# Five streams of expert tiles with one weight transfer each, and the results added by two column-half scatters

**Trace summary.** One profiled execution on the slowest core, in us unless ns is written; L12 is line 12 of the kernel. 1 busy time (PEld: TensorE's weight loads), 2 busy tenths in 40 slices (PEclk: granted clock), 3 DMA queues, 4 the chain that ended last, 5 costly groups with the idle time before them and its releaser, 6 DMA issues.

```text
span 1368.8 us, 22772 instructions; the slowest of 8 cores (1338.6 to 1368.8 us)
## 1 busy us (share of the span) xinstructions
PE 1216.8 (89%) x7460; PEld 639.3 (47%) x7592; DVE 631.3 (46%) x1532; ACT 587.0 (43%) x1111; POOL 252.0 (18%) x267
## 2 busy tenths in 40 slices
PE   5879999999999999998888687899999989797993
PEld 1556665444545555444444343344445545353451
DVE  4465544576667766775757453422332212121210
ACT  3675535545446646565575635311003223232321
POOL 0000000001100110110100101300024546464551
PEclk9999999999999999999999899999999999998997
DMA  8713419878799599496491033560959576968844
GB/s 255 262 48 78 93 47 143 135 153 128 129 150 172 148 144 166 109 135 158 74 185 51 32 78 139 106 149 9 356 206 320 110 192 106 326 96 214 215 76 72
DMA packets 55067, 197.28 MB, mean 144 GB/s; under 512 B 14300, under 2 KB 14684, under 8 KB 52136
## 3 DMA queue, kind: packets, MB, share of 16 engines
q0 software_dynamic: 33328, 123.16, 46.7%
q1 hardware_dynamic: 21624, 72.67, 17.6%
HBM read 318.91 MB, written 74.01 MB: 287 GB/s over the span
## 4 chain that ended last, share of the span: by engine, by line
PE 49%; DMA 22%; issue 9%; DVE 8%; ACT 7%; SPq 1%; POOL 1%; DVEq 0%; ACTq 0%; POOLq 0%
DMA out<-YB,tix 18%; PE po L1287 13%; PE sp L1273 10%; PE sp L1377 6%; PE po L1439 4%; PE po L1301 4%; PE po L1238 4%; PE po L1222 3%; PE sp L1347 2%; DMA xs<-xkv 2%; DVE st L696 2%; PE po L1361 2%; DVE st L697 1%; ACT XT L1073 1%; DVE lb L730 1%
## 5 line engine op out<-in xcount | busy, mean ns | idle before, releaser
L1287 PE MATMUL po<-XN,PT 128*128 128x512 bf16 x1042 | 246.5, 385 | 7.6 <-ACT XT L1073 5.0
L1273 PE MATMUL sp<-XT,QT 128*128 128x512 bf16 x1064 | 246.7, 382 | 3.1 <-ACT XT L1073 1.5
L1273 PEld LDWEIGHTS sp<-XT,QT 128*128 128x128 bf16 x1088 | 105.6, 99 | 124.3 <-issue 4.9
L1287 PEld LDWEIGHTS po<-XN,PT 128*128 128x128 bf16 x1088 | 104.9, 99 | 121.3 <-issue 13.7
L1347 PE MATMUL sp<-W,XTG 128*128 128x512 bf16 x604 | 144.0, 388 | 17.9 <-DMA W<-wb,widx 16.7
L1361 PE MATMUL po<-W,HT 128*128 128x512 bf16 x608 | 139.9, 379 | 6.3 <-DMA W<-wb,widx 4.1
L938 DVE COPY HT<-sp 128x1024 bf16<-128x1024 bf16 x39 | 27.0, 692 | 250.4 <-PE sp L1337 228.9
L1189 ACT ACTIVATE HS<-sp 128x512 bf16<-128x512 f32 x78 | 46.5, 597 | 186.5 <-PE sp L1347 176.2
L1377 PE MATMUL sp<-QT,WGU 128*128 128x512 bf16 x499 | 114.2, 387 | 3.5 <-DVE HB L947 2.8
L775 DVE SCALAR_TENSOR_TENSOR O<-O,corr,po 128x512 f32<-128x512 f32 x112 | 82.1, 744 | 46.4 <-PE po L1287 45.4
L1347 PEld LDWEIGHTS sp<-W,XTG 128*128 128x128 bf16 x624 | 60.4, 100 | 85.8 <-issue 23.6
(11 more groups left out here) (163 smaller groups left out, 1611.9 us busy)
## 6 DMA issues: line engine op xcount, KB each, us to landing
O<-xkv SPq DMA_DIRECT2D x48, 512.0 KB, 14.0
wb<-w1p POOLq DMA_DIRECT2D x32, 512.0 KB
wb<-w2p POOLq DMA_DIRECT2D x32, 512.0 KB
xs<-xkv SPq DMA_DIRECT2D x28, 512.0 KB, 12.1
out<-O SPq DMA_DIRECT2D x22, 512.0 KB, 9.9
xr<-xkv SPq DMA_DIRECT2D x16, 512.0 KB, 6.3
WQF<-wqt SPq DMA_DIRECT2D x8, 512.0 KB, 14.6
WKF<-wkt SPq DMA_DIRECT2D x16, 256.0 KB, 14.5
```

The source lines that it names most:

```text
L1273: mm = e.matmul(sp[j][:, h * 512:h * 512 + 512], QT[:, d * 2048 + t * 128:d * 2048 + t * 128 + 128], XT[kb % 2][:, h * 4096 + d * 512:h * ...
L1287: mm = e.matmul(ring[n % 4], PT[x % 3][:, c * 128:c * 128 + 128], XN[kb % 2][:, c * 1024 + h * 512:c * 1024 + h * 512 + 512], start=(c == ...
```

**Timings so far.**

| what | us |
|---|---|
| time, median of 3 runs | 1370.55 (1365.41 to 1371.96) |
| time of the profiled execution | 1370.56 |
| its span, the slowest core (core 6) | 1368.8 |
| spans of the 8 cores | 1338.6 to 1368.8 |

**Reference program.**

```python
x = x + attention(layernorm(x), W, b)          # x (2, 8192, 1024), causal, one head of 1024
xf = layernorm(x)                              # rows of 1024
probs = softmax(xf @ router_w)                 # 8 experts
topw, topi = top_k(probs, 2)
h = silu(einsum('nd,edf->nef', xf, w1))        # w1 (8, 1024, 1024)
ye = einsum('nef,efd->ned', h, w2)             # w2 (8, 1024, 1024)
routed = einsum('ne,ned->nd', combine, ye)     # combine: topw at the two chosen experts
shared = sigmoid(xf @ shared_gate_w) * (silu(gate) * up @ shared_down)
x = x + routed + shared
```

**Change tried.**

`STREAMS` goes from 3 to 5, streams of 8 tiles. The two weights of an expert lie side by side in DRAM and in SBUF, and one indirect DMA of 32 KB per partition (4 MB) brings both. The buffer of step s is asked for again once the second product of step s is done, for step s + 5. Two of the five buffers lie where `O[0..7]` and `O[8..15]` are, so their first load waits for those tiles' write to `out`; another needs the end of the down projection. Each result is added by two scatters of 128 rows of 2 KB, one for the left and one for the right 512 columns, each waiting for the add before of its own half.

```diff
-STREAMS = 3
+STREAMS = 5
-TILE_OF = [(s % STREAMS) * (NS // STREAMS) + s // STREAMS for s in range(NS)]
+TILE_OF = [(s % STREAMS) * -(-NS // STREAMS) + s // STREAMS for s in range(NS)]
...
-    wb1 = dram("wb1", [1024, 8192], BF16, kind="Internal")
-    wb2 = dram("wb2", [1024, 8192], BF16, kind="Internal")
+    wb = dram("wb", [1024, 16384], BF16, kind="Internal")
...
-    W1 = [at("W10", 8192, BF16, 131072), at("W11", 8192, BF16, 65536), at("W12", 8192, BF16, 163840)]
-    W2 = [at("W20", 8192, BF16, 147456), at("W21", 8192, BF16, 81920), at("W22", 8192, BF16, 180224)]
+    w_at = [131072, 65536, 0, 163840, 32768]
+    W12 = [at(f"W12{i}", 16384, BF16, w_at[i]) for i in range(STREAMS)]
+    W1, W2 = [v[:, 0:8192] for v in W12], [v[:, 8192:16384] for v in W12]
...
         def add_to_out(s):
             w.wait_ge(a_y, s + 1)
             w.wait_ge(v_cf, s + 1)
-            w.wait_ge(d_out, 16 * NT)
-            if s > 0:
-                w.wait_ge(d_sum[(s - 1) % NYB], 16 * ((s - 1) // NYB + 1))
-            e.indirect_dma_start(out, bass.IndirectOffsetOnAxis(ap=tix[:, s:s + 1], axis=0), YB[s % NYB][:], None,
-                                 compute_op=ALU.add).then_inc(d_sum[s % NYB], 16)
+            for half in range(2):
+                w.wait_ge(d_out[half], 128)
+            for h in range(2):
+                if s > 0:
+                    w.wait_ge(d_sum[h][(s - 1) % NYB], 16 * ((s - 1) // NYB + 1))
+                e.indirect_dma_start(out_halves, bass.IndirectOffsetOnAxis(ap=tix[:, 2 * s + h:2 * s + h + 1], axis=0),
+                                     YB[s % NYB][:, h * 512:h * 512 + 512], None,
+                                     compute_op=ALU.add).then_inc(d_sum[h][s % NYB], 16)
...
         w.wait_ge(d_cast, 16 * 64)
-        load_w1(0)
         w.wait_ge(s_gu, 64)
-        load_w2(0)
-        load_w1(1)
-        load_w2(1)
-        load_w1(2)
+        load_w(0)
+        load_w(1)
+        w.wait_ge(d_out[0], 128)
+        load_w(2)
         w.wait_ge(s_dp, NT)
         for s in range(3, NXG):
             gather_rows(s)
-        load_w2(2)
+        load_w(3)
+        w.wait_ge(d_out[1], 128)
+        load_w(4)
         for s in range(NS + 1):
             if s + NXG < NS:
                 gather_rows(s + NXG)
-            if s + 3 < NS:
-                w.wait_ge(s_g1, 2 * s + 2)
-                load_w1(s + 3)
-            if s >= 1 and s + 2 < NS:
-                w.wait_ge(s_g2, s)
-                load_w2(s + 2)
+            if s >= 1 and s - 1 + STREAMS < NS:
+                w.wait_ge(s_g1, 2 * s)
+                w.wait_ge(s_g2, s)
+                load_w(s - 1 + STREAMS)
             if s >= 1:
                 add_to_out(s - 1)
```

More of the change, by code:

```diff
@@ L78, in build_program @@
     rwgh = dram("rwgh", [128, 72])
-    consth = dram("consth", [128, 145])
+    consth = dram("consth", [128, 147])
     identh = dram("identh", [128, 256], BF16)
@@ L166, in build_program @@
     rwg = small("rwg", 72, BF16)
-    const = small("const", 145)
+    const = small("const", 147)
     iota8, io16, lt8 = const[:, 0:8], const[:, 8:24], const[:, 24:88]
     tile_of, pcol, trash, tokid = const[:, 88:127], const[:, 127:128], const[:, 128:129], const[:, 129:145]
+    trash_half = [const[:, 145:146], const[:, 146:147]]
     ident2 = small("ident2", 256, BF16)
@@ L192, in build_program @@
                                    enumerate(("of_tile", "n_of", "row_of", "same"))]
-    xidx, widx, tix = small("xidx", NS, U32), small("widx", NS, U32), small("tix", NS, U32)
+    xidx, widx, tix = small("xidx", NS, U32), small("widx", NS, U32), small("tix", 2 * NS, U32)
     coef = small("coef", NS)
@@ L217, in build_program @@
     d_stage = {key: S("st_%s%d" % key) for key in stage}
-    d_xr, d_wv, d_dw, d_out, d_spill, d_back = S("d_xr"), S("d_wv"), S("d_dw"), S("d_out"), S("d_spill"), S("d_back")
+    d_xr, d_wv, d_dw, d_spill, d_back = S("d_xr"), S("d_wv"), S("d_dw"), S("d_spill"), S("d_back")
+    d_out = many("d_out", 2)
     d_gu = many("d_gu", 8)
-    d_w1 = many("d_w1", STREAMS)
-    d_w2 = many("d_w2", STREAMS)
+    d_w12 = many("d_w12", STREAMS)
     d_cast = S("d_cast")
@@ L224, in build_program @@
     d_xg = many("d_xg", NXG)
-    d_sum = many("d_sum", NYB)
+    d_sum = [many("d_suml", NYB), many("d_sumr", NYB)]
     s_m, s_uw = S("s_m"), S("s_uw")
@@ L576, in sync_program @@
             w.wait_ge(v_y, t + 1)
-            e.dma_start(out=out[t * 128:(t + 1) * 128, :], in_=O[t][:]).then_inc(d_out, 16)
-        e.wait_ge(d_out, 16 * NT)
+            e.dma_start(out=out[t * 128:(t + 1) * 128, :], in_=O[t][:]).then_inc(d_out[t // 8], 16)
+        for half in range(2):
+            e.wait_ge(d_out[half], 128)
     def pool_program(e):
@@ L588, in pool_program @@
         last_row = e.to_reg(1023)
+        out_halves = out.rearrange("r (h c) -> (r h) c", h=2)
         def cast_piece(n):
             ex, c = n // 8, n % 8
-            src, dst = (w1p, wb1) if c < 4 else (w2p, wb2)
-            c = c % 4 * 2048
-            e.dma_start(out=dst[ex * 128:ex * 128 + 128, c:c + 2048], in_=src[ex][:, c:c + 2048]).then_inc(d_cast, 16)
+            src = w1p if c < 4 else w2p
+            k = c % 4 * 2048
+            e.dma_start(out=wb[ex * 128:ex * 128 + 128, c * 2048:c * 2048 + 2048],
+                        in_=src[ex][:, k:k + 2048]).then_inc(d_cast, 16)
         def scatter_rows(t):
@@ L609, in gather_rows, with load_w @@
                                  bass.IndirectOffsetOnAxis(ap=xidx[:, s:s + 1], axis=0)).then_inc(d_xg[s % NXG], 16)
-        def load_w1(s):
+        def load_w(s):
             q = s % STREAMS
[L613 to L619, removed]
+            e.indirect_dma_start(W12[q][:], None, wb, bass.IndirectOffsetOnAxis(ap=widx[:, s:s + 1], axis=0),
+                                 bounds_check=last_row, oob_is_err=False).then_inc(d_w12[q], 16)
         def add_to_out(s):
@@ L684, in pool_program @@
         for s in range(NS - NYB, NS):
-            e.wait_ge(d_sum[s % NYB], 16 * (s // NYB + 1))
+            for h in range(2):
+                e.wait_ge(d_sum[h][s % NYB], 16 * (s // NYB + 1))
     def vector_program(e):
@@ L884, in tables @@
             w.wait_ge(v_tab, 8)
-            e.tensor_tensor(out=same[:, 3:NS], in0=es[:, 3:NS], in1=es[:, 0:NS - 3], op=ALU.is_equal).then_inc(v_tab, 1)
-            e.tensor_scalar(out=widx[:, 0:3], in0=es[:, 0:3], scalar1=128.0, scalar2=pcol, op0=ALU.mult,
+            e.tensor_tensor(out=same[:, STREAMS:NS], in0=es[:, STREAMS:NS], in1=es[:, 0:NS - STREAMS],
+                            op=ALU.is_equal).then_inc(v_tab, 1)
+            e.tensor_scalar(out=widx[:, 0:STREAMS], in0=es[:, 0:STREAMS], scalar1=128.0, scalar2=pcol, op0=ALU.mult,
                             op1=ALU.add).then_inc(v_tab, 1)
-            e.tensor_scalar(out=tmp2[:, 3:NS], in0=es[:, 3:NS], scalar1=128.0, scalar2=pcol, op0=ALU.mult,
+            e.tensor_scalar(out=tmp2[:, STREAMS:NS], in0=es[:, STREAMS:NS], scalar1=128.0, scalar2=pcol, op0=ALU.mult,
                             op1=ALU.add).then_inc(v_tab, 1)
             w.wait_ge(v_tab, 11)
-            e.scalar_tensor_tensor(out=widx[:, 3:NS], in0=same[:, 3:NS], scalar=65536.0, in1=tmp2[:, 3:NS],
+            e.scalar_tensor_tensor(out=widx[:, STREAMS:NS], in0=same[:, STREAMS:NS], scalar=65536.0, in1=tmp2[:, STREAMS:NS],
                                    op0=ALU.mult, op1=ALU.add).then_inc(v_tab, 1)
@@ L924, in row_facts @@
             e.tensor_tensor(out=coef[:, s:s + 1], in0=tmp2[:, 2 * s:2 * s + 1], in1=g[:, 514:515], op=ALU.add)
-            e.tensor_scalar(out=tix[:, s:s + 1], in0=tmp2[:, 2 * s + 1:2 * s + 2], scalar1=trash, scalar2=None,
-                            op0=ALU.add).then_inc(v_cf, 1)
+            for h in range(2):
+                done = e.tensor_scalar(out=tix[:, 2 * s + h:2 * s + h + 1], in0=tmp2[:, 2 * s + 1:2 * s + 2],
+                                       scalar1=trash_half[h], scalar2=2.0, op0=ALU.add, op1=ALU.mult)
+            done.then_inc(v_cf, 1)
         def turned_x(s):
@@ L1193, in scalar_program @@
                 if s > NYB:
-                    w.wait_ge(d_sum[(s - 1) % NYB], 16 * ((s - 1 - NYB) // NYB + 1))
+                    for h in range(2):
+                        w.wait_ge(d_sum[h][(s - 1) % NYB], 16 * ((s - 1 - NYB) // NYB + 1))
                 e.activation(out=YB[(s - 1) % NYB][:], in_=po[(s - 1) % 2][:], func=AF.Identity,
@@ L1341, in into_hidden @@
             w.wait_ge(v_tx, s + 1)
-            w.wait_ge(d_w1[s % STREAMS], 16 * (s // STREAMS + 1))
+            w.wait_ge(d_w12[s % STREAMS], 16 * (s // STREAMS + 1))
             for h in range(2):
@@ L1353, in out_of_hidden @@
             w.wait_ge(v_th, s + 1)
-            w.wait_ge(d_w2[s % STREAMS], 16 * (s // STREAMS + 1))
             if s < 2:
@@ L1511, in _prep_shared @@
         row(np.arange(8)), row(128 * np.arange(16)), row(np.arange(8)[None, :] < np.arange(8)[:, None]),
```

(3 more changed lines are left out.)

**Effect.** New time over old: 1.005, so close to no change.

| kernel | median, us | spans of the 8 cores, us |
|---|---|---|
| before | 1370.38 (20 runs) | 1338.6 to 1368.8 |
| changed | 1378.76 (20 runs) | 1351.5 to 1374.7 |

The ratio of the changed kernel to the one before is 1.005, with a 95% interval of 1.0031 to 1.007: it is slower by some 7 us. In this and in the experiments' ratios, runs in which the cores of one die ran at a lower granted clock are left out; that leaves one experiment (first_loads) with two times and no interval.

A forecast was written before the change was run, and what follows sets the result against it. The prediction took TensorE's last stage, with its waits for weights, and the tail of adds to bound the gain: 22 in the loop - 6 at the start + 8 in the tail = 24 us, slightly less for the slowest core: 1348 us, range 1330 to 1367.

The forecast's parts named there:

- The waits for weights inside the loop should go: Last stage's loop: buffers asked for four steps ahead, not two; waits and most slower steps after them go, 20 to 25 us gained.
- The start costs 5 to 8 us of waits: Start of the last stage: fourth and fifth weights, 4 MB each, asked for late; steps 3 and 4 wait 5 to 8 us.
- Half adds that overlap shorten the tail: Behind the last matmul: two overlapping half adds lag less behind TensorE; tail from 22 to about 14 us, 8 us gained.
- The strongest way to a slower time: Last stage's adds: two halves need 9 us a step, not 7.80, queued behind 4 MB; about 1385 us; slower: chance 0.12.
- The other half of this rival: Last stage's DMA queue: adds queue behind 4 MB weight transfers instead of 2 MB ones; part of the 1385 us case.
- The sum of 24 us: Whole gain in the last stage and tail: 22 - 6 + 8 = 24 us, a little less on the slowest core.

The follow-up runs named there:

- first_loads: The changed kernel with the first loads of the fourth and fifth buffer issued but moving nothing: 1361.6 and 1370.2 us, 0.985 and 0.991 of the kernel before.

**Why the prediction was wrong.**

I forecast 1348 us, between 1330 and 1367; measured were 1378.76 us against 1370.38, a ratio of 1.005.

**The main cause.** The weights of the next expert still came late, because GpSimd, the engine that asks for them, was waiting for adds. It works in order, and its adds lie in one queue with the weight transfers: a half add lands in 4.9 us by itself and in 17.4 us behind a 4 MB transfer, and each add waits for the one before it. With adds that go to four targets and do not wait for one another, the last stage and what follows it took 332.5 us in the mean of the eight cores, against 350.2 for the changed kernel and 345.6 for the kernel before, and the kernel took 0.9941 of the time before instead of 1.005. Of these 17.7 us, 11.9 lie in the stage's 39 steps from step 6 on, and the rest behind the last of them.

The second cause is the start, and it is what makes the kernel slower than before. The fourth and fifth buffer come free only at and behind the end of the down projection, and the slowest core asks for their first weights, 4 MB each, at 1026 and 1033 us, when TensorE has begun the stage at 1021.5. The first six steps took 54.0 us instead of 44.6; with the adds that do not wait they took 53.9, and with the movement of these two loads taken away 45.0. In all, the change lost 9.4 us in the first six steps, gained 2.9 us in the other 32 and 1.9 us behind them, which is the 4.6 us from 345.6 to 350.2.

**Point by point.**

- *The waits for weights inside the loop should go, 20 to 25 us gained, because a buffer is asked for four steps, 31 us, ahead.* This step failed, and it is the largest miss: the 32 steps from step 6 on went from 268.3 to 265.4 us, a gain of 2.9. Without any change of expert they take 249.2 us, so 19 us were there to be gained in the mean. The buffer is free that early, but GpSimd stood in its wait for the preceding add: for step 20 of the slowest core it asked 13.6 us late, and TensorE waited 7.0 us.
- *The start costs 5 to 8 us of waits at the fourth and fifth weights.* Of the waits themselves this was right, 3.47 + 3.17 = 6.6 us on the slowest core. The first six steps lost more, 9.4 us in the mean. The sum had no term for the slower products behind some of these waits, nor for the single transfer: with the two weights of an expert in two transfers again these steps took 47.8 us instead of 54.0, as the first product then need not wait for the second weight. The same 8 MB also put the adds 18.7 us behind at step 1, against 1.4 before. With all expert changes taken away from both kernels that lag cost nothing (9.7 us between the two, 330.0 and 320.3, of which 9.5 in the first six steps); with them it cost some 4 us in the steps after.
- *Half adds that overlap shorten the tail from 22 to about 14 us.* This step failed too: the tail, from the last second product to the end, went from 20.9 to 19.1 us in the mean. Without expert changes it was 14.2 us, but with full adds it was 14.4, so it is the lag of the adds that makes the tail long, and the half adds shorten it only as far as they shorten the lag. In the changed kernel with one add per result instead of two, the time was 1.0186 of that before instead of 1.005, so the half adds are worth 1.4% there. Alone on the kernel before they gave 0.9963, with a tail of 15.3 us instead of 20.9 and a stage of 330.5 us instead of 324.7.
- *The strongest way to a slower time: two half adds need more than 7.80 us and set the pace.* Not this either. They land in 4.9 us each and overlap; where the adds are behind, GpSimd's issuing sets their pace, 6.3 us a step, which leaves 1.5 us a step to work off a stall. With the two weights by two transfers again it was 7.76 us and the kernel took 1.0135. Five streams alone, with two transfers and one add, took 1.0109. The other half of this rival, adds that queue behind 4 MB transfers, is what the runs showed.
- *The sum of 24 us, from the slowest core alone, less 2 us because others have fewer waits.* That core had the most waits for weights of all eight, 20.8 us; the mean was 12.0. The time goes by the slowest core, so this alone does not make the sum wrong; that the slowest core would still wait 19.9 us for weights does.

The Trainium skill, page "DMA: Bandwidth & Descriptors", section "SWDGE vs HWDGE vs iDMA", says that of the queues which GpSimd's DMAs use only one is allocated. The traces agree: adds issued behind a weight transfer landed with it, at 17.4 instead of 4.9 us. The Trainium skill's section "Anatomy of one DMA — SWDGE (gpsimd) path" on the same page fits a DMA of this path as 2.0 us plus its bytes at 436 GB/s, by which 4.19 MB would be an estimated 11.6 us. Here the load for step 20 took 17.6 us, from its issue at 1173.64 us to TensorE's first product on it at 1191.26, with adds and gathers in the same queue; the measurement decides.

Late requests are not the only thing that keeps the waits. In the changed kernel with adds that do not wait, one core still waits 19.4 us for weights, 9.7 of them at the start. For the rest its trace shows three streams changing expert close together: three transfers of 4 MB moved one after another from 1135 to 1187 us, and the last landed 32.9 us after its issue, more than the 31 us of lead. What stays open is how much of this another order of the tiles would save, and what the kernel would take with the first loads of the fourth and fifth buffer made earlier; neither was run.

**What to carry to other kernels.**

A prefetch is as early as the engine that issues it, not as early as its buffer: when one in-order engine issues large loads and also waits for small dependent transfers in the same queue, each large load stalls the small ones until it has landed, and that wait delays the next load. Before adding buffers, see when their first fill can start and who waits for it, and do not join two loads into one where the first user needs only half: here that cost 6.2 us at the start. And compare what the issuing engine needs per step with the step itself, since the difference is all there is to work off a stall. Here that difference was 1.5 us a step, so that a half add held up by 17.4 - 4.9 = 12.5 us would take eight steps to make good.

**What the runs showed of the hardware that was not expected.**

- GpSimd needs the same time to issue an indirect add of 128 rows of 2 KB as one of 4 KB (1.59 us in the changed kernel, 1.615 before), and the same for a weight transfer of 32 KB rows as for one of 16 KB rows (1.03 and 1.00 us). A transfer all of whose rows are out of range still takes GpSimd 1 us to issue (0.99 to 1.03 us in the kernel before without expert changes).
- Some waits cost more than their length. On core 7 of the changed kernel the 16 products behind the wait of 3.47 us took 5.30 us, with a granted clock of 0.66 of the full 2.4 GHz between 1046 and 1051 us; the 16 products behind the wait of 3.17 us took 3.61 us, with the clock at 1.00, as elsewhere. Over the whole execution, the kernel with five streams, one transfer and one add had a granted clock of 0.951 to 0.958 by core, against 0.962 to 0.971 in the kernel before without expert changes.
